# Rounding the high parts of the expert weights on ScalarE, expert by expert, and semaphores in place of three drains on GpSimd

## The chip, the cores and the metric

The kernel runs on the 8 cores of one Trainium2 chip. Each core is given its own rows; no core waits for another. The metric is the device time in microseconds, and it is that of the slowest core. Engine names in the profile: PE is TensorE (PEld its weight loads), DVE is VectorE, ACT is ScalarE, POOL is GpSimd, SP is SyncE. A q behind a name is the engine's instruction queue or sequencer.

## What is computed

The reference joins four layers. An image part (4 x 512 tokens) goes through four small attentions; a text part (4 x 77 tokens) is gathered from an embedding table and goes through four transformer layers. Both then go through a linear attention with a residual, and through a second attention whose output y feeds eight experts. All experts are computed for all tokens, each weighted by a softmax gate:

```python
y = o.transpose(0, 2, 1, 3).reshape(b, n, d) @ Wo
gate = jax.nn.softmax(y @ gate_W + gate_b, axis=-1)
hid = jax.nn.gelu(jnp.einsum('bnd,edf->bnef', y, W1) + b1)      # E = 8 experts, d = 128, f = 512
eo = jnp.einsum('bnef,efd->bned', hid, W2) + b2
out = jnp.einsum('bned,bne->bnd', eo, gate)
```

The text part starts with `x = item_emb[item_seq] + pos_emb`, then a layer norm, then the attention of layer 0.

## The kernel before

Two cores share one of the four batch elements: each computes its image and text keys in full, and 64 of every 128 image rows and 39 of the 77 text rows of the last stages, 295 rows in all (padded to 296 columns). Every engine has one program, written out by hand. `image_steps`, `text_steps` and `expert_steps` list the steps; `run` merges them for each engine: a step of the text chain stands behind as many image steps of that engine as its table `TEXT_AFTER` says, and the expert steps come last. An engine takes part in a step only if it has a function of that name, so the list of steps fixes each engine's own order, and between engines there are only semaphores. TensorE's steps can have matmuls on a tile `warm` ahead of them that compute nothing needed (`KEEP_WARM`).

The start. SyncE issues the loads in the order of the code: the token weights and image, constants, `pos`, the first text weights, the first row vectors, `pad` (the text mask), `txt_b1` (the text bias), `mix`; it then waits for the gather and issues the rest. GpSimd clears tiles, waits for the token indices, and issues the gather of the 77 text rows into `tx` (L467), on its own DMA queue. Behind that it clears `tv` and all of `tones`, drains (L473), sets two quarters of `tones` to one (L474, L475), and clears further tiles up to L482. Its next steps are `text_mask` (L541 to L544: waits for `pad` and the constants, makes `identb` and the additive mask `tmaskb`, with a drain between the two operations on `pad`) and `text_bias` (L548 to L551: waits for `txt_b1`, splits it into `b1_high` and `b1_low`, makes `picked`, with a drain ahead of the subtraction). Only then comes `t_turn1` of layer 0: `tx_res` (L569), and `tx_rs` (L486), the reciprocal root of the variance of each text row, which waits for VectorE's `tx_ve` (L1377). VectorE's `tx_n` (L1445) needs `tx_rs`; TensorE's turn of `tx_n` (L609) needs `tx_n` and opens the text layer. TensorE's turn of `nmax` (`max_rows`, L609), the row maxima of the image attention, stands a little behind it in TensorE's order.

The expert stage. W1 and y are split into a high part, rounded to fp32r, and a low part, the rest, also fp32r. Expert 0 is computed in fp32. For experts 1 to 7, `up(e)` on TensorE is four blocks f of three matmuls (w1_high with y_high, w1_high with y_low, w1_low with y_high) of 296 columns each; the whole step waits for `w1_split` >= e. ScalarE's `up(e)` is one Gelu (L1259) per block. `spread(e)` multiplies the gate out, VectorE's `gate_hidden(e)` (L1571) scales the Gelus by it, and `down(e)` is four matmuls in fp32 (each shows as two). TensorE's order around expert e is up(e+1), spread(e+1), down(e), up(e+2). `w1_low` has room for all experts, `w1_high` for three.

Both parts are made by GpSimd: `split(e)` copies `w1` to `w1_high` (L528), drains, and subtracts (L530). split(1) stands ahead of `y` (the same split of y, L534 and L536), the others follow in a row behind it: split(2) once the gate is through, split(e) for e > 3 once up(e-2) has used the buffer.

Of the kernel before, what the change touches and what calls it, by code (L numbers as in the profile page):

```python
# [18 lines left out]
ALU = mybir.AluOpType  # L19
# [108 lines left out]

def expert_steps():

    steps = [("split", 1), ("gate", 0), ("y", 0), ("gate_split", 0), ("up", 0), ("up", 1), ("gate_turn", 0)]
    steps += [("split", e) for e in range(2, E)]
    for e in range(E):
        if e >= 1 and e + 1 < E:
            steps += [("up", e + 1), ("spread", e + 1)]
        if e >= 1:
            steps.append(("gate_hidden", e))
        steps.append(("down", e))
        if e == 0:
            steps += [("spread", 0), ("spread", 1)]  # L140
        steps.append(("gate_out", e))
    return steps + [("finish", 0)]
# [42 lines left out]
def fusion_kernel(nc, A, out_img, out_txt):  # L185
    ctx = ExitStack()
    with ctx:
# [196 lines left out]
        for n in ("""in_tok in_tokv in_const in_masks in_idx in_pos in_pad in_mix in_b1 in_cols in_rows0 in_rows in_txth0 in_txtw0 in_txtw1 in_txtw2 in_txtw3 in_lin in_ffn in_w1 in_w2 warm_ready embedded  # L384
                  zeroed prepared b1_split
                  projected qk_high k_spread v_copied qk_ready score max_done row_full row_done st_full exp_done pv_full tok_out
                  tok_stat lin_rate lin_norm lt_full lt_done kq_full lin_exp lk_done lq_done v_full v_done kt_full kt_done qbd a_full masked o_full on_done
                  state_full sbd ot_full ot_done y_lin resid f_rate f_norm
                  ft_full ft_done kv_full kv_done q_full q_bd q_sq ssq_full rq_done k_sq k_rate k_norm fkt_full fkt_done
                  fs_full f_max f_exp f_prob fpt_full fpt_done fo_full fo_done y_full y_done w1_split y_split wo_done gate_w_full gate_w_done   # L390
                  g_full g_shift g_exp g_ready gt_full gt_done gs_full gs_done up_full gelu down_full res_full res_done hid_gated gs_used acc_done fin_full fin_done fin_copied stored
                  t_sum t_stat t_rate t_norm t_res t_n1 t_h1 t_kv t_q t_qs t_ks t_vs t_s t_sh t_e t_pt t_pTa t_pTb t_pv t_ctx  t_o t_n2 t_h2 t_f1 t_g t_f2
                         x_pe x_act x_dve x_pool""").split():
            S[n] = ctx.enter_context(nc.semaphore(n))
# [61 lines left out]
        def _(pool):  # L456
# [12 lines left out]
                in_offset=bass.IndirectOffsetOnAxis(ap=tok_idx[:, 0:1].bitcast(U32), axis=0),  # L469
            ).then_inc(S["embedded"], 16)  # L470
            pool.memset(tv[:, :, :], 0.0)
            pool.memset(tones[:, :, :], 0.0)
            pool.drain()  # L473
            pool.memset(tones[:, 0, 0:HD], 1.0)  # L474
            pool.memset(tones[:, 1, HD:2 * HD], 1.0)  # L475
            pool.memset(xv[:, :, LV:LVA], 1.0)
# [40 lines left out]
                power(rq[:, :], rq[:, :], TT).then_inc(S["rq_done"], 1)  # L517

            def split(e):
                if e == 1:  # L520
                    pool.wait_ge(S["f_prob"], TT)
                    pool.wait_ge(*x_at("dve", "probs"))
                    pool.wait_ge(S["in_w1"], 16 * E)
                if e == 2:
                    pool.wait_ge(S["g_ready"], 1)
                if e > 3:
                    pool.wait_ge(S["up_full"], EK * (e - 2))
                pool.tensor_copy(w1_high[:, e % 3, :], w1[:, e, :])  # L528
                pool.drain()
                pool.tensor_tensor(w1_low[:, e, :], w1[:, e, :], w1_high[:, e % 3, :].bitcast(F32), ALU.subtract).then_inc(S["w1_split"], 1)  # L530

            def y(_):
# [5 lines left out]
            def text_mask(_):  # L538
                pool.wait_ge(S["in_pad"], 16)
                pool.wait_ge(S["in_const"], 16)  # L540
                pool.tensor_copy(identb[:, :], ident)  # L541
                pool.tensor_scalar(pad[:, :], pad[:, :], 0.0, NEG, ALU.is_equal, ALU.mult)
                pool.drain()
                pool.tensor_tensor(tmaskb[:, :], pad[:, :], const("tmask", TXT, TXT), ALU.add).then_inc(S["prepared"], 1)  # L544

            def text_bias(_):
                pool.wait_ge(S["in_b1"], 16)
                pool.tensor_copy(b1_high[:, :], txt_b1[:, :])  # L548
                pool.tensor_copy(picked[:, :, :], ident[:, 0:KT * LAYERS].unsqueeze(2).broadcast_to([P, KT * LAYERS, TXT]))  # L549
                pool.drain()  # L550
                pool.tensor_tensor(b1_low[:, :], txt_b1[:, :], b1_high[:, :].bitcast(F32), ALU.subtract).then_inc(S["b1_split"], 1)  # L551

            def prepare(_):
# [585 lines left out]
        def _(act):  # L1139
# [10 lines left out]
            def project(_):  # L1150
# [12 lines left out]
                for a in (2, 3):  # L1163
                    part = slice(32 * a, 32 * (a + 1))
                    copy(kbd[part, a, :], kT[part, :]).then_inc(S["k_spread"], 1)

            def turned(u):
                act.wait_ge(S["st_full"], u + 1)
                if u >= 3:
# [187 lines left out]
            def x_f_values(_):  # L1357
                act.wait_ge(*x_at("pe", "f_outputs"))
                copy(foT[:, NOWN:NROWS], ps[:, TA, 0:OWNT]).then_inc(S["x_act"], 1)

            run("scalar", dict(gate_weights=gate_weights, project=project, turned=turned, lin_turn=lin_turn, lin_keys=lin_keys, lin_values=lin_values, lin_turn_keys=lin_turn_keys,
                     lin_turn_out=lin_turn_out, f_turn=f_turn, f_kv=f_kv, f_query=f_query, turn_rows=turn_rows, f_turn_keys=f_turn_keys, f_scores=f_scores,
                     f_turn_probs=f_turn_probs, gate=gate, up=up, spread=spread, finish=finish, t_turn1=t_turn1, t_project=t_project,
                     t_shift_a=t_shift_a, t_shift_b=t_shift_b, t_turn_a=t_turn_a, t_turn2=t_turn2, t_up=t_up, x_turn=x_turn,
# [477 lines left out]
```

## Time and profile before

| | |
|---|---|
| median of 3 runs | 179.89 us (179.22 to 182.76) |
| profiled execution | 180.38 us |
| its slowest core (6), first to last instruction | 178.6 us |
| spans of the 8 cores | 175.4 to 178.6 us |
| TensorE busy, core 6 | 162.7 us (91%) |
| VectorE / ScalarE / GpSimd busy | 100.0 / 74.1 / 50.1 us |
| chain that ended last: TensorE / VectorE / ScalarE / GpSimd | 64% / 13% / 6% / 5% |

The page is of core 6. "Idle before" is the time in which an engine had nothing to run ahead of an instruction, and behind the arrow stands what ended it. In a timeline a row with xN is N instructions of one kind in a row, and its duration is that of all. "Issue" is idle time that ends with nothing the profile shows; a drain is such a time. The granted clock is that of TensorE: 1.0 is 2.4 GHz, 0.5 is 1.2 GHz, and a figure between them is a mean over both.

### The profile page before, as it was taken

Reading aid. Unit: us, or ns where it says so; the run is one execution under the profiler, and the core shown is the slowest. Engines: PE = TensorE matmul, PEld = TensorE weight load, DVE = VectorE, ACT = ScalarE, POOL = GpSimd, SP = SyncE. Lnnn points to the kernel's source line nnn. Section 1 sums busy time; section 2 is a strip of 40 time slices with the busy share of each in tenths; the row PEclk is TensorE's granted clock in tenths of the full one; section 3 lists DMA queues with packets and bytes.
Section 4 is the critical chain, followed back from the end, with each engine's and each line's share of the span. In section 5 each row is a group of like instructions: output and inputs, shape, how many; then the busy total and the mean of one; then the engine's idle time right before and its main releaser. Section 6 shows DMA issues by size and latency. Waiting matters only on the chain.

```text
span 178.6 us, 3187 instructions; the slowest of 8 cores (175.4 to 178.6 us)
## 1 busy us (share of the span) xinstructions
PE 162.7 (91%) x1168; PEld 124.7 (70%) x1174; DVE 100.0 (56%) x272; ACT 74.1 (41%) x162; POOL 50.1 (28%) x91
## 2 busy tenths in 40 slices
PE   7984999999999979799999996999889998999993
PEld 5652778987899645677677875656765587888881
DVE  3294767287642882634868455636565234866442
ACT  2250135845267545062321156541444295333430
POOL 7056002110073142201050524360120488451000
PEclk9999699999999999957999999999999999999999
DMA  5659998980000000000000000000000000000001
GB/s 129 123 154 260 331 305 199 358 299 29 0 6 2 0 0 0 4 0 0 2 4 0 4 0 0 0 0 4 0 2 4 0 0 0 0 4 0 2 0 34
DMA packets 5435, 10.06 MB, mean 56 GB/s; under 512 B 1171, under 2 KB 2260, under 8 KB 5420
## 3 DMA queue, kind: packets, MB, share of 16 engines
q1 hardware_dynamic: 5156, 9.78, 18.5%
q8 instruction: 9, 0.15, 0.4%
q10 hardware_dynamic: 232, 0.04, 0.3%
q0 software_dynamic: 32, 0.04, 0.1%
q14 instruction: 6, 0.05, 0.1%
HBM read 9.71 MB, written 0.15 MB: 55 GB/s over the span
## 4 chain that ended last, share of the span: by engine, by line
PE 64%; DVE 13%; issue 8%; ACT 6%; POOL 5%; DVEq 2%; POOLq 1%
PE ps L612 57%; PE ps L609 6%; ACT L1148 1%; DVE la L1464 1%; POOL tx_rs L486 1%; POOLq L473 1%; DVE nmax L1413 1%; DVE ts L1625 1%; DVE tok_o L1431 1%; POOL picked L549 1%; DVEq L1624 1%; DVE tx_n L1445 1%; DVE xl L1445 1%; DVE tnm L1623 1%; ACT fqbd L1211 1%
## 5 line engine op out<-in xcount | busy, mean ns | idle before, releaser
L612 PE MATMUL ps<-warm 128*128 128x252 bf16 (+2 forms) x114 | 22.3, 322 | 1.7 <-POOL warm L457 1.3
L1259 ACT ACTIVATE hid<-ps,cols 128x296 f32<-128x296 f32 x32 | 13.8, 506 | 11.0 <-PE ps L612 10.9
L612 PE MATMUL ps<-hid,w 128*128 128x296 f32 x64 | 17.2, 414 | 0.5 <-DVE hid L1571 0.5
L612 PEld LDWEIGHTS ps<-warm 128*128 128x128 bf16 x120 | 12.4, 110 | 7.3 <-issue 2.7
L612 PEld LDWEIGHTS ps<-v_tok,probT 128*128 128x128 f32 x128 | 15.9, 192 | 1.1 <-ACT probT L1171 0.8
L612 PE MATMUL ps<-v_tok,probT 128*128 128x65 f32 x128 | 16.3, 271 | 0.2 <-DVE tok_o L1431 0.2
L1571 DVE TENSOR_TENSOR hid<-ps,hid 128x296 f32<-128x296 f32 x28 | 11.1, 458 | 7.7 <-PE ps L612 7.4
L612 PEld LDWEIGHTS ps<-hid,w 128*128 128x128 f32 x64 | 11.7, 190 | 3.7 <-DVE hid L1571 0.7
L1171 ACT ACTIVATE probT<-ps 128x512 f32<-128x512 f32 x16 | 9.2, 590 | 10.7 <-PE ps L612 10.7
L1148 ACT ACT_TABLE_LOAD x9 | 11.5, 1283 | 0.2
L1413 DVE TENSOR_REDUCE nmax<-ps 128x1 f32<-128x512 f32 x16 | 10.7, 684 | 0.4 <-PE ps L612 0.3
L612 PE MATMUL ps<-y_high,w_high 128*128 128x296 f32 x28 | 9.7, 345 | 0.0
L575 POOL TENSOR_TENSOR tx_res<-tx,rows 77x128 f32<-77x128 f32 x4 | 1.8, 453 | 27.9 <-DVE tx L1647 27.9
L530 POOL TENSOR_TENSOR w_low<-w,w_high 128x512 fp32r<-128x512 f32 x7 | 8.9, 1277 | 1.0
L612 PEld LDWEIGHTS ps<-lv,la 128*128 128x128 f32 x64 | 8.2, 192 | 0.3
L612 PEld LDWEIGHTS ps<-thT,txt_w 128*128 128x128 f32 x48 | 7.5, 226 | 1.3 <-issue 0.8
L612 PE MATMUL ps<-y_high,w_low 128*128 128x296 f32 x28 | 8.4, 299 | 0.0
L612 PE MATMUL ps<-y_low,w_high 128*128 128x296 f32 x28 | 8.3, 298 | 0.0
L612 PE MATMUL ps<-kbd,qT 128*128 128x512 f32 x16 | 7.4, 482 | 0.7 <-DVE nmax L1413 0.7
L612 PE MATMUL ps<-thT,txt_w 128*128 128x77 f32 x48 | 7.8, 307 | 0.2 <-ACT thT L1301 0.2
L612 PE MATMUL ps<-lv,la 128*128 128x65 f32 x64 | 7.9, 269 | 0.0
L612 PE MATMUL ps<-q2T,kbd 128*128 128x256 f32 x32 | 7.7, 321 | 0.0
(312 smaller groups left out, 351.8 us busy)
## 6 DMA issues: line engine op xcount, KB each, us to landing
w<-in_w SPq DMA_DIRECT2D x16, 256.0 KB, 12.7
txt_w<-in_txt_w SPq DMA_DIRECT2D x3, 768.0 KB, 11.6
lin_w<-in_lin_w SPq DMA_DIRECT2D x1, 640.0 KB, 9.3
txt_w<-in_txt_w SPq DMA_DIRECT2D x1, 512.0 KB, 3.3
rows<-in_rows SPq DMA_DIRECT2D x1, 308.0 KB
ffn_w<-in_ffn_w SPq DMA_DIRECT2D x1, 260.0 KB, 10.9
tok_w<-in_tok_w SPq DMA_DIRECT2D x2, 128.0 KB, 3.5
xT<-in_xT SPq DMA_DIRECT2D x1, 256.0 KB, 2.9
```

Of the source, the lines that this page charges most:

```text
L473: pool.drain()
L486: return pool.tensor_tensor(dst, src, neghalf[0:rows_, 0:n], ALU.pow)
L530: pool.tensor_tensor(w1_low[:, e, :], w1[:, e, :], w1_high[:, e % 3, :].bitcast(F32), ALU.subtract).then_inc(S["w1_split"], 1)
L575: pool.tensor_tensor(tx_res[:, :], tx[:, :], row("b2", l), ALU.add).then_inc(S["t_res"], 1)
L609: return pe.transpose(dst, src, cst[0:rows_in, CONST["ident"]:CONST["ident"] + rows_in])
L612: return pe.matmul(dst, lhsT, rhs, start=start, stop=stop, skip_group_check=True)
L1148: act.activation(unused[:, k:k + 1], nothing[:, :], function)
L1171: act.activation(probT[:, u % 3, :, :, :], ps[:, 2 + u % 2, :].rearrange("p (k t l) -> p k t l", k=2, t=2), ACT.Exp, scale=DQ ** -0.5).the ...
L1259: act.activation(hid[:, e % 2, f, :], ps[:, (0, 1, TA, TB)[f], 0:NALL], ACT.Gelu_apprx_tanh, bias=col("eb", e * EK + f)).then_inc(S["gelu" ...
L1413: dve.tensor_reduce(nmax[:, i, c:c + 1], ps[:, u % 2, :], AX.X, ALU.max, negate=True).then_inc(S["max_done"], 1)
L1445: return dve.scalar_tensor_tensor(dst, x, mean, rate.broadcast_to([n, D]), ALU.subtract, ALU.mult)
L1571: dve.tensor_tensor(hid[:, e % 2, f, :], ps[:, 4 + e % 2, 0:NALL], hid[:, e % 2, f, :], ALU.mult).then_inc(S["hid_gated"], 1)
```

## The change

There are two parts. First, three drains of GpSimd go. The clearing of `tones` is divided into the quarters that the two ones do not touch, so that nothing need be waited for; in `text_mask` and `text_bias` the second operation waits for a semaphore that the first one raises. Second, `split` is divided: ScalarE has a step `split` that copies `w1` to `w1_high` and raises `w1_rounded`; GpSimd's `split` waits for that and subtracts. The places of `split` in the list of expert steps change.

```diff
@@ expert_steps
-    steps = [("split", 1), ("gate", 0), ("y", 0), ("gate_split", 0), ("up", 0), ("up", 1), ("gate_turn", 0)]
-    steps += [("split", e) for e in range(2, E)]
+    steps = [("split", 1), ("gate", 0), ("y", 0), ("gate_split", 0), ("up", 0), ("split", 2), ("up", 1), ("gate_turn", 0)]
     for e in range(E):
         if e >= 1 and e + 1 < E:
-            steps += [("up", e + 1), ("spread", e + 1)]
+            steps += [("up", e + 1), ("spread", e + 1)] + [("split", e + 2)] * (e + 2 < E)
@@ gpsimd
             pool.memset(tv[:, :, :], 0.0)
-            pool.memset(tones[:, :, :], 0.0)
-            pool.drain()
+            pool.memset(tones[:, 0, HD:2 * HD], 0.0)
+            pool.memset(tones[:, 1, 0:HD], 0.0)
             pool.memset(tones[:, 0, 0:HD], 1.0)
@@ gpsimd, split
-                if e == 1:
-                    pool.wait_ge(S["f_prob"], TT)
-                    pool.wait_ge(*x_at("dve", "probs"))
-                    pool.wait_ge(S["in_w1"], 16 * E)
                 if e == 2:
                     pool.wait_ge(S["g_ready"], 1)
-                if e > 3:
-                    pool.wait_ge(S["up_full"], EK * (e - 2))
-                pool.tensor_copy(w1_high[:, e % 3, :], w1[:, e, :])
-                pool.drain()
+                pool.wait_ge(S["w1_rounded"], e)
                 pool.tensor_tensor(w1_low[:, e, :], w1[:, e, :], w1_high[:, e % 3, :].bitcast(F32), ALU.subtract).then_inc(S["w1_split"], 1)
@@ gpsimd, text_mask
-                pool.tensor_scalar(pad[:, :], pad[:, :], 0.0, NEG, ALU.is_equal, ALU.mult)
-                pool.drain()
+                pool.tensor_scalar(pad[:, :], pad[:, :], 0.0, NEG, ALU.is_equal, ALU.mult).then_inc(S["pad_scaled"], 1)
+                pool.wait_ge(S["pad_scaled"], 1)
@@ gpsimd, text_bias
-                pool.tensor_copy(b1_high[:, :], txt_b1[:, :])
+                pool.tensor_copy(b1_high[:, :], txt_b1[:, :]).then_inc(S["b1_rounded"], 1)
                 pool.tensor_copy(picked[:, :, :], ident[:, 0:KT * LAYERS].unsqueeze(2).broadcast_to([P, KT * LAYERS, TXT]))
-                pool.drain()
+                pool.wait_ge(S["b1_rounded"], 1)
@@ scalar
+            def split(e):
+                if e == 1:
+                    act.wait_ge(S["in_w1"], 16 * E)
+                    act.wait_ge(S["f_prob"], TT)
+                    act.wait_ge(*x_at("dve", "probs"))
+                if e > 3:
+                    act.wait_ge(S["up_full"], EK * (e - 2))
+                copy(w1_high[:, e % 3, :], w1[:, e, :]).then_inc(S["w1_rounded"], 1)
```

ScalarE's order from the copy of the text's y input (`foT`) on, before the change; `lg` is the exp of the gate, `hid` the Gelus, here of experts 0 and 1 and then of all others:

```order
L1141 ACTIVATE foT<-ps 128x39
L1250 ACTIVATE lg<-lg 128x24
L1148 ACT_TABLE_LOAD
L1148 ACTIVATE unused<-nothing 1x1
L1259 ACTIVATE hid<-ps,cols 128x296 x8
L1141 ACTIVATE gate_b<-ps 128x296
L1259 ACTIVATE hid<-ps,cols 128x296 x24
```

The same stretch after the change, up to the Gelus of expert 4:

```order
L1133 ACTIVATE foT<-ps 128x39
L1133 ACTIVATE w1_high<-w1 128x512
L1251 ACTIVATE lg<-lg 128x24
L1140 ACT_TABLE_LOAD
L1140 ACTIVATE unused<-nothing 1x1
L1260 ACTIVATE hid<-ps,cols 128x296 x4
L1133 ACTIVATE w1_high<-w1 128x512
L1260 ACTIVATE hid<-ps,cols 128x296 x4
L1133 ACTIVATE gate_b<-ps 128x296
L1260 ACTIVATE hid<-ps,cols 128x296 x4
L1133 ACTIVATE w1_high<-w1 128x512
L1260 ACTIVATE hid<-ps,cols 128x296 x4
```

A copy to `w1_high` now stands ahead of the gate's exp (expert 1), behind the Gelus of expert 0 (expert 2) and, from expert 3 on, behind the four Gelus of the expert before it.

GpSimd's last steps before the change, from the last reciprocal root of the text part on:

```order
L486 TENSOR_TENSOR xrq<-xrq,neghalf 78x1
L528 CAST w1_high<-w1 128x512
L530 TENSOR_TENSOR w1_low<-w1,w1_high 128x512
L534 CAST y_high<-y_all 128x296
L536 TENSOR_TENSOR y_low<-y_all,y_high 128x296
L528 CAST w1_high<-w1 128x512
L530 TENSOR_TENSOR w1_low<-w1,w1_high 128x512
```

And after it, to the end of its program:

```order
L485 TENSOR_TENSOR xrq<-xrq,neghalf 78x1
L522 TENSOR_TENSOR w1_low<-w1,w1_high 128x512
L526 CAST y_high<-y_all 128x296
L528 TENSOR_TENSOR y_low<-y_all,y_high 128x296
L522 TENSOR_TENSOR w1_low<-w1,w1_high 128x512 x6
```

The copies are gone from GpSimd, and each subtraction now waits for ScalarE. TensorE's, VectorE's and SyncE's orders are the same as before.

## Rows read from the trace of the kernel before

**Rows 1.** Spans of the cores: span, mean granted TensorE clock.

```profile
core 3: 178.2 us, clock 0.968
core 4: 175.4 us, clock 1.000
...
core 6: 178.6 us, clock 0.969
```

**Rows 2.** Timeline, core 6, GpSimd, start: start, duration, engine, line, operation [idle before].

```profile
3.01 1.22 POOL L467 DMA_INDIRECT tx<-in_item_emb,tok_idx  x1 [0.79 <-DMA tok_idx<-in_tok_idx]
...
10.53 0.11 POOL L474 MEMSET tones<- 77x16 f32 x1 [5.88 <-issue]
...
11.98 0.28 POOL L541 CAST identb<-cst 128x128 bf16<-128x128 f32 x1
...
13.17 0.34 POOL L544 TENSOR_TENSOR tmaskb<-pad,cst 77x77 bf16<-77x77 f32 x1 [0.15 <-issue]
13.46 0.29 POOL L548 CAST b_high<-txt_b 128x128 fp32r<-128x128 f32 x1
...
15.88 0.58 POOL L486 TENSOR_TENSOR tx_rs<-tx_ve,neghalf 77x1 f32<-77x1 f32 x1
```

**Rows 3.** DMA issues: bytes each, microseconds from issue to landing.

```profile
txt_b<-in_txt_b SPq DMA_DIRECT2D x1, 64.0 KB, 6.4
...
tx<-in_item_emb,tok_idx POOLq DMA_INDIRECT x1, 7.4
```

**Rows 4.** Timeline, core 6, VectorE, start.

```profile
13.34 0.15 DVE L1377 TENSOR_SCALAR tx_ve<-tx_mv 77x1 f32<-77x1 f32 x1
...
16.49 0.35 DVE L1445 SCALAR_TENSOR_TENSOR tx_n<-tx,tx_mv,tx_rs 77x128 f32<-77x128 f32 x1 [2.40 <-POOL tx_rs L486]
```

**Rows 5.** Timeline, core 6, TensorE: the start, then near 73 us.

```profile
14.24 0.47 PE L612 MATMUL ps<-kbd,qT 128*128 128x512 f32 x1 [0.17 <-DVE nmax L1413]
16.90 0.28 PE L609 MATMUL ps<-cst,tx_n 77*128 77x77 f32 x1 [2.19 <-DVE tx_n L1445]
...
23.97 0.44 PE L609 MATMUL ps<-cst,nmax 128*128 128x128 f32 x2 [0.43 <-DVE nmax L1413]
...
73.31 0.44 PE L612 MATMUL ps<-txt_w,tcT 128*77 128x128 f32 x2 [0.89 <-DVE tcT L1643]
```

**Rows 6.** Windows, core 6: busy time by engine, then TensorE's granted clock, DMA share, GB/s.

```profile
17.00:19.00 2.00, 2.00 (x13) 1.81 (x14) 1.45 (x3) 0.42 (x1) 0.00 (x0) 0.57 0.77 250
...
78.00:80.00 2.00, 2.00 (x9) 1.71 (x10) 0.00 (x0) 0.88 (x4) 0.00 (x0) 0.50 0.00 0
```

**Rows 7.** Timeline, core 4, TensorE, start.

```profile
17.42 0.28 PE L609 MATMUL ps<-cst,tx_n 77*128 77x77 f32 x1 [2.30 <-DVE tx_n L1445]
...
23.39 0.44 PE L609 MATMUL ps<-cst,nmax 128*128 128x128 f32 x2 [0.43 <-DVE nmax L1413]
```

**Rows 8.** Timeline, core 6, TensorE, experts 3 and 4, first matmul.

```profile
153.65 0.52 PE L612 MATMUL ps<-y_high,w_high 128*128 128x296 f32 x1
...
157.41 0.52 PE L612 MATMUL ps<-y_high,w_high 128*128 128x296 f32 x1
```

**Rows 9.** Timeline, core 6, GpSimd, expert stage.

```profile
143.04 0.43 POOL L534 CAST y_high<-y_all 128x296 fp32r<-128x296 f32 x1 [2.35 <-DVE y_all L1538]
...
160.25 1.27 POOL L530 TENSOR_TENSOR w_low<-w,w_high 128x512 fp32r<-128x512 f32 x1
```

**Rows 10.** Timeline, core 6, SyncE's DMA queue, start.

```profile
4.26 0.35 SPq L421 DMA_DIRECT2D txt_b<-in_txt_b  x1
```

**Rows 11.** Timeline, core 6, ScalarE, expert stage.

```profile
142.39 0.22 ACT L1250 ACTIVATE lg<-lg 128x24 f32<-128x24 f32 x1 [1.46 <-DVE lg L1545]
...
149.96 1.73 ACT L1259 ACTIVATE hid<-ps,cols 128x296 f32<-128x296 f32 x4
...
158.24 1.73 ACT L1259 ACTIVATE hid<-ps,cols 128x296 f32<-128x296 f32 x4 [2.03 <-PE ps L612]
```

**Rows 12.** Groups by line and form, ScalarE: shapes, count, busy us, mean ns.

```profile
L1141 ACT ACTIVATE kbd<-kT 32x512 fp32r<-32x512 f32 x2 | 1.3, 626 | 0.8 <-DVE kT L1398 0.7
```

More of the change, by code:

```diff
@@ L389, in fusion_kernel @@
                   ft_full ft_done kv_full kv_done q_full q_bd q_sq ssq_full rq_done k_sq k_rate k_norm fkt_full fkt_done
-                  fs_full f_max f_exp f_prob fpt_full fpt_done fo_full fo_done y_full y_done w1_split y_split wo_done gate_w_full gate_w_done
+                  pad_scaled b1_rounded fs_full f_max f_exp f_prob fpt_full fpt_done fo_full fo_done y_full y_done w1_rounded w1_split y_split wo_done gate_w_full gate_w_done
                   g_full g_shift g_exp g_ready gt_full gt_done gs_full gs_done up_full gelu down_full res_full res_done hid_gated gs_used acc_done fin_full fin_done fin_copied stored
@@ L1359, in x_f_values @@
                 copy(foT[:, NOWN:NROWS], ps[:, TA, 0:OWNT]).then_inc(S["x_act"], 1)
-            run("scalar", dict(gate_weights=gate_weights, project=project, turned=turned, lin_turn=lin_turn, lin_keys=lin_keys, lin_values=lin_values, lin_turn_keys=lin_turn_keys,
+            run("scalar", dict(split=split, gate_weights=gate_weights, project=project, turned=turned, lin_turn=lin_turn, lin_keys=lin_keys, lin_values=lin_values, lin_turn_keys=lin_turn_keys,
                      lin_turn_out=lin_turn_out, f_turn=f_turn, f_kv=f_kv, f_query=f_query, turn_rows=turn_rows, f_turn_keys=f_turn_keys, f_scores=f_scores,
```

## The prediction

> **What bounds the kernel now.** I read the spans of the cores first. They differ by 3.2 us between core 4 (175.4) and core 6 (178.6), and they go with the granted clock of TensorE: 1.000 on core 4, 0.968 and 0.969 on cores 3 and 6 [rows 1]. The profiled execution took 180.38 us, its slowest core 178.6, so 1.8 us lie outside that span. The time is the slowest core's: a term counts in full only if all cores have it.
>
> Then I read core 6 engine by engine. TensorE runs one fixed order and is nearly always busy, so a step ahead of it that gets shorter moves everything behind it, and a wait put in front of it does too. Two stretches are touched.
>
> The first is the start. GpSimd issues the gather at 3.01 and then stands idle for 5.88 us, up to 10.53 [rows 2]. The gather needs 7.4 us to land [rows 3], so it lands at 10.41: the first drain of the change waits for that landing, 0.12 us behind it. After it GpSimd works without a pause from 10.53 to the first row rate tx_rs, which ends at 15.88 + 0.58 = 16.46 [rows 2]. VectorE's tx_n starts 0.03 us later, after 2.40 us of idling, though its input tx_ve was done at 13.34 + 0.15 = 13.49 [rows 4]. TensorE's turn of tx_n follows at 16.90, after 2.19 us without work, so it had been free since 14.71 [rows 5]. This idle time has an aftermath: between 17 and 19 us core 6 is granted 0.57 of the clock, a mix of the two levels 1.2 and 2.4 GHz [rows 6]. Core 4 idles as long (2.30 us) and keeps its clock. From the turn of tx_n to the turn of nmax it needs 23.39 - 17.42 = 5.97 us [rows 7], core 6 needs 23.97 - 16.90 = 7.07 [rows 5]. The lost clock costs 1.10 us there.
>
> The second is the expert stage. TensorE does an expert in 157.41 - 153.65 = 3.76 us [rows 8], packed; GpSimd has each pair of high and low parts ready long before. The low part for expert 7 ends at 160.25 + 1.27 = 161.52 [rows 9], while TensorE reaches that expert three periods after 157.41, near 168.7.
>
> The rest of the span is not touched. One thing in it matters: at 73.31 TensorE comes out of a wait of 0.89 us [rows 5], and behind it core 6 falls to a granted 0.50, all at 1.2 GHz, at 78 to 80 us [rows 6]. From the turn of nmax on core 6 takes 178.6 - 23.97 = 154.63 us and core 4 175.4 - 23.39 = 152.01: this second loss costs 2.6 us.
>
> **The change part by part.**
>
> *The drains.* Without the first drain the ten memsets behind it follow at 4.65 instead of 10.53. They take 11.98 - 10.53 = 1.45 us [rows 2], the divided tones one more memset of about 0.1, so GpSimd is free near 6.2. It next waits for the loads of pad and of the text bias. The bias lands at 4.26 + 6.4 = 10.66 [rows 3, 10]; pad is issued one ahead of it on the same queue and has no landing in the trace. From the bias to the end of tx_rs GpSimd needs 16.46 - 13.46 = 3.00 us [rows 2], which gives 13.66, earlier than the 14.10 that tx_ve allows (13.49 + 0.03 + 0.58). From pad it needs 16.46 - 11.98 = 4.48, less 0.25 for the two small drains, of which one shows as 0.15 [rows 2]. So pad costs nothing if it lands before 9.9. Bounds: nothing lost at the good end (tx_n at 14.13, and the turn at 14.71 where TensorE comes free: 2.19 us earlier); pad as late as the bias, 10.66, gives tx_rs at 14.9 and a gain of 1.6; pad only just before its use at 11.98 leaves 0.3. I take 2.2, since pad is issued ahead of the bias and is a small load.
>
> TensorE then no longer idles before the turn, and I expect it to keep its clock, so core 6 needs the 5.97 us of core 4: 1.1 more. The bounds for this are 0 and 1.1. The start gives 3.3 on a core like 6 and 2.2 on one like 4. The two small drains that became semaphore waits are inside this sum. What moves up behind the start (the waits of layer 1 and later on their weights) has its data: the loads are issued behind the gather's landing, which does not move.
>
> A rule on the drain speaks against this term. The Trainium skill (PSUM — Partial Sum Buffer, "Engine vs sequencer instructions") says that a drain waits for the engine to go fully idle. Read narrowly, GpSimd was idle once the memsets had ended at 4.65, and taking the drain out would give about 0.15; the sum would then be 183.3. The row decides: this drain ended with the gather's landing.
>
> *The first split.* ScalarE now copies expert 1's high part behind foT and ahead of the gate's exp. There it was idle for 1.46 us up to 142.39 [rows 11], and the copy is 0.63 by the nearest row, a 512-column copy from SBUF into fp32r [rows 12]. It ends near 141.6, the low part (1.27) near 142.9, and GpSimd's next piece of work, the copy of y, started at 143.04 because it waited for y [rows 9]. It costs nothing; the cover is about 0.2 us, and without it the first half-precise matmuls would be late by the excess.
>
> *The later splits.* This is the price. Before, GpSimd ran up to two experts ahead. Now ScalarE's copy for expert e+1 stands behind the four Gelus of expert e, and the low part waits for that copy. For expert 5 on the old times: the Gelus of expert 4 end at 158.24 + 1.73 = 159.97 [rows 11]; copy 0.63 to 160.60; handover 0.03; low part 1.27 to 161.90; handover, 161.93. TensorE would have come to expert 5 at 157.41 + 3.76 = 161.17. It waits 0.76. The wait repeats, since the chain starts from the matmuls it has itself delayed: the period becomes 3.76 + 0.76 = 4.5 us. Experts 4, 5, 6 and 7 pay it. Expert 3 does not: its chain starts at 149.96 + 1.73 = 151.69 [rows 11] and is through at 153.65, just when TensorE arrived [rows 8]. Experts 1 and 2 have their high parts before and between the first Gelus. So 4 x 0.76 = 3.0. Bounds: if ScalarE lets the copy overlap the last Gelu by 0.1, 2.6; if each handover costs 0.06 more and expert 3 is caught too, 3.6. I take 3.1. While TensorE waits, its queue holds the whole next expert; VectorE's gating has its input and is not late for anything else.
>
> *The sum.* -3.3 + 3.1 = -0.2 on core 6: 180.38 becomes 180.2. The profiled execution is 0.5 above the median of the three runs (179.89), so 179.7 as a median. If core 6 loses no clock at 73 us in the new run, it is 2.6 faster and a core like 4 sets the end: 175.4 - 2.2 + 3.1 + 1.8 = 178.1.
>
> **The rivals.** *A: the expert chain stays hidden* (ScalarE's copy slips in early, or GpSimd is quicker than 1.27). Then only the start counts: 179.7 - 3.1 = 176.6. Against it stand three durations in a row with no slack between them; for it, only that each margin is under a microsecond.
>
> *B: the start gives little*, since pad or another load takes the drain's place. The start then gives 0.3 and no clock: 180.4 - 0.3 + 3.1 - 0.5 = 182.7. For it: the landing of pad is not in the trace. Against it: the bias issued behind pad lands at 10.66.
>
> *C: the new waits cost the clock*, which ends on the slow side. Four waits of 0.76 us, one per expert, are close to the 0.89 us behind which cores 3 and 6 fell to 1.2 GHz while six cores did not. One such fall costs 2.6: 182.3. It decides from the second fall on the same core: 184.9, slower by over 2%. Against it: between the waits TensorE is packed with 296-column matmuls, unlike the stretch before 73 us. The Trainium skill (TensorE: Matmul & The Clock Gate, "A second HAM failure mode") tells of a kernel whose short idle times between groups of matmuls made the clock swing; here the trace shows such a fall behind 0.89 us on two cores of eight.
>
> **How the numbers follow.** My forecast, both terms real and nearly cancelling, has 0.62; A 0.10; B 0.12; C 0.16 (0.12 with one fall, 0.04 with two). The likeliest is 179.7, and its own range is 177.6 (no late fall, the cheap bound of the chain) to 181.0. The range of all: below 177.0 lies most of A (0.08), above 182.6 half of B (0.06) and the second fall (0.04), together 0.18, so 177.0 to 182.6. Two per cent, which is what a measurement of this kernel can tell from no change, is 3.6 us: faster means below 176.3 (the fast half of A, 0.06), slower above 183.5 (two falls and the tail of B, 0.08), so no change 0.86.
>
> **What would show it.** In the new profile GpSimd should run its memsets from 4.65 and idle ahead of pad or the bias instead; tx_n should start near 14.1 and TensorE's turn of tx_n without an idle time; the granted clock from 17 to 22 us should be 1.0. In the expert stage TensorE should wait 0.7 to 0.8 us four times for w1_low, with a period near 4.5 us, and expert 3 hardly. It is wrong if tx_n still starts after 16 (B), if the period stays 3.76 (A), or if the granted clock of the slowest core falls after 150 us (C).

## The result and the profile after

The changed kernel takes 182.51 us (median of 5 runs, 182.01 to 183.19) where the kernel before, run beside it, takes 179.84 (179.22 to 182.76): a ratio of 1.015 (1.010 to 1.020). It is slower by less than two per cent. The forecast was 179.7. The ratio compares runs in which neither die ends over 1% behind the other, which one core with a long clock fall can cause, so where that matters below the median over all runs stands beside it.

The profiled execution takes 182.03 us, its slowest core 180.2 against 178.6. The spans, to be held against [rows 1]:

```profile
core 0: 174.7 us, clock 1.000
core 1: 174.4 us, clock 1.000
core 2: 176.5 us, clock 1.000
core 3: 180.2 us, clock 0.971
core 4: 174.5 us, clock 1.000
core 5: 175.1 us, clock 0.999
core 6: 178.5 us, clock 0.981
core 7: 175.6 us, clock 0.996
```

Six cores end between 174.4 and 176.5 us, where before the eight ended between 175.4 and 178.6; one is slower than any before. In all five runs the slowest core is one whose clock stands at 0.971 or 0.972.

The timeline of core 3, start. GpSimd (answers to [rows 2]):

```profile
3.20 1.22 POOL L466 DMA_INDIRECT tx<-in_item_emb,tok_idx  x1 [0.98 <-DMA tok_idx<-in_tok_idx]
...
4.68 0.12 POOL L471 MEMSET tones<- 77x16 f32 x1
...
10.90 0.29 POOL L533 CAST identb<-cst 128x128 bf16<-128x128 f32 x1 [4.64 <-DMA pad<-in_pad]
...
14.54 0.58 POOL L485 TENSOR_TENSOR tx_rs<-tx_ve,neghalf 77x1 f32<-77x1 f32 x1
```

The drain's 5.88 us are gone, but GpSimd now idles 4.64 us until `pad` lands, just ahead of 10.90. From there to `tx_rs` it works without a pause. TensorE on the same core, at the start, near 71 us and at three later landmarks (answers to [rows 5]):

```profile
15.56 0.29 PE L601 MATMUL ps<-cst,tx_n 77*128 77x77 f32 x1 [1.35 <-DVE tx_n L1446]
...
21.54 0.44 PE L601 MATMUL ps<-cst,nmax 128*128 128x128 f32 x2 [0.43 <-DVE nmax L1414]
...
65.41 0.60 PE L601 MATMUL ps<-cst,lk 128*128 128x128 f32 x4
...
70.87 0.69 PE L604 MATMUL ps<-txt_w,tcT 128*77 128x128 f32 x2 [0.89 <-DVE tcT L1644]
...
144.06 0.52 PE L604 MATMUL ps<-y_high,w_high 128*128 128x296 f32 x1
...
176.70 0.67 PE L601 MATMUL ps<-cst,acc 128*128 128x128 f32 x3 [0.39 <-DVE acc L1590]
```

The same landmarks on core 3 before the change:

```profile
16.41 0.29 PE L609 MATMUL ps<-cst,tx_n 77*128 77x77 f32 x1 [1.96 <-DVE tx_n L1445]
...
23.49 0.44 PE L609 MATMUL ps<-cst,nmax 128*128 128x128 f32 x2 [0.43 <-DVE nmax L1413]
...
67.37 0.60 PE L609 MATMUL ps<-cst,lk 128*128 128x128 f32 x4
...
144.38 0.52 PE L612 MATMUL ps<-y_high,w_high 128*128 128x296 f32 x1
...
174.69 0.68 PE L609 MATMUL ps<-cst,acc 128*128 128x128 f32 x3 [0.38 <-DVE acc L1589]
```

From the turn of `tx_n` to that of `nmax` there are 5.98 us, and all eight cores show 5.97 or 5.98, so the early clock loss is gone in this run. The wait of 0.89 us for `tcT` is what it was. Windows of core 3 (answer to [rows 6]; the third column from the right is the granted clock):

```profile
17.00:19.00 2.00, 1.92 (x11) 1.11 (x10) 2.00 (x5) 0.49 (x2) 0.00 (x0) 1.00 1.00 333
70.00:71.00 1.00, 0.13 (x1) 0.13 (x2) 0.74 (x2) 0.00 (x0) 0.00 (x0) 0.96 0.00 0
...
75.00:80.00 5.00, 5.00 (x25) 3.23 (x23) 1.67 (x4) 3.19 (x5) 0.00 (x0) 0.50 0.00 0
80.00:81.00 1.00, 1.00 (x4) 0.40 (x3) 0.28 (x1) 0.63 (x2) 0.00 (x0) 0.50 0.00 0
81.00:82.00 1.00, 1.00 (x11) 1.00 (x9) 0.94 (x1) 0.00 (x0) 0.00 (x0) 0.92 0.00 0
```

The clock is 1.0 at 17 to 19 us, and then falls to 1.2 GHz from 71 to 81 us. The page's own line shows it as the one dent:

```profile
PEclk9999999999999998559999999999999999999999
```

Two landmarks of TensorE enclose the fall: the turn of `lk` just ahead of it and the first y_high matmul far behind it. They are 74.4 us apart on a core that keeps its clock, 78.65 on core 3 and 77.03 on core 6. So the fall costs 4.2 us on core 3 and 2.6 on core 6; before, it cost 2.6 on cores 3 and 6. The expectations below use a nearer landmark, the turn of `lo`, which stands 11.11 us behind `lk` on a core that keeps its clock. Measured up to there the same falls cost 4.1, 2.5 and 2.4 us, and the rest of each lies behind `lo`.

The expert stage on core 3 (answers to [rows 8, 9, 11]), TensorE's first matmul of experts 4 and 5, then ScalarE and GpSimd:

```profile
157.19 0.41 PE L604 MATMUL ps<-y_high,w_high 128*128 128x296 f32 x1 [0.34 <-POOL w_low L522]
...
161.56 0.41 PE L604 MATMUL ps<-y_high,w_high 128*128 128x296 f32 x1 [0.34 <-POOL w_low L522]
...
153.54 1.74 ACT L1260 ACTIVATE hid<-ps,cols 128x296 f32<-128x296 f32 x4 [2.17 <-PE ps L604]
155.17 0.62 ACT L1133 ACTIVATE w_high<-w 128x512 fp32r<-128x512 f32 x1
...
155.87 1.27 POOL L522 TENSOR_TENSOR w_low<-w,w_high 128x512 fp32r<-128x512 f32 x1 [3.15 <-ACT w_high L1133]
```

The period is 161.56 - 157.19 = 4.37 us instead of 3.76, four times. (Of these 0.61 us only 0.34 show as idle time, since without a wait the first matmul starts before the row of the eight matmuls ahead of it ends.) The stage, from the first y_high matmul to the turn of `acc`, takes 32.64 us instead of 30.31. Four times 0.61 is 2.44; 0.10 of it comes back in VectorE's add into `acc`, which takes 0.47 us instead of 0.57.

Added up on core 3, against the same core before: -0.85 (turn of `tx_n` at 15.56 instead of 16.41), -1.10 (early clock loss), +1.64 (late fall, 78.65 instead of 77.01 from `lk` to the first y_high matmul), +2.33 (expert stage) = +2.02; the spans show 180.2 - 178.2 = 2.0. Against the slowest core before (178.6) 1.6 are left.

### The profile page after: what moved, and what is told of

The parts are those of the page before. It is cut to its first block, busy times and chain, and to the rows that moved or that the text cites. A ratio compares the mean times of both kernels' runs of the same rounds, so it can differ in the third digit from the quotient of the medians.

```text
span 180.2 us, 3185 instructions; the slowest of 8 cores (174.4 to 180.2 us)
## 1 busy us (share of the span) xinstructions
PE 164.6 (91%) x1174; PEld 124.7 (69%) x1174; DVE 99.8 (55%) x272; ACT 77.9 (43%) x169; POOL 45.8 (25%) x85
## 4 chain that ended last, share of the span: by engine, by line
PE 53%; DVE 14%; ACT 12%; issue 7%; POOL 5%; DMA 4%; DVEq 2%; SPq 2%; POOLq 1%; ACTq 0%
PE ps L604 47%; PE ps L601 6%; DMA pad<-in_pad 4%; ACT hid L1260 3%; ACT L1140 3%; POOL w_low L522 2%; SPq L420 2%; DVE nmax L1414 1%; DVE la L1465 1%; DVE tkbd L1612 1%; POOL tx_rs L485 1%; ACT w_high L1133 1%; DVE ts L1626 1%; DVEq L1625 1%; DVE tok_o L1432 1%
## 5 line engine op out<-in xcount | busy, mean ns | idle before, releaser
L604 PE MATMUL ps<-warm 128*128 128x252 bf16 (+2 forms) x120 | 23.8, 322 | 1.3 <-POOL warm L456 1.3
L1140 ACT ACT_TABLE_LOAD x9 | 11.5, 1283 | 0.2
L604 PE MATMUL ps<-y_high,w_high 128*128 128x296 f32 x28 | 9.1, 327 | 1.3 <-POOL w_low L522 1.3
L604 PEld LDWEIGHTS ps<-lv,la 128*128 128x128 f32 x64 | 9.8, 227 | 0.3
L604 PE MATMUL ps<-lv,la 128*128 128x65 f32 x64 | 9.5, 304 | 0.0
L604 PEld LDWEIGHTS ps<-thT,txt_w 128*128 128x128 f32 x48 | 7.0, 215 | 1.4 <-issue 0.8
L604 PEld LDWEIGHTS ps<-y_high,w_high 128*128 128x128 f32 x28 | 5.3, 188 | 3.4 <-POOL w_low L522 3.2
```

The costliest lines, as they stand in the source:

```text
L604: return pe.matmul(dst, lhsT, rhs, start=start, stop=stop, skip_group_check=True)
L1140: act.activation(unused[:, k:k + 1], nothing[:, :], function)
```

## The experiments

**The two halves apart.** The drains alone: the changed kernel with the split of before (GpSimd copies, drains and subtracts) and the list of expert steps of before.

> Only the three drains of the start are gone; GpSimd still makes w1_high and w1_low as in the kernel before. Theory A (the start gains about 3.4 us of TensorE on the mean core and 2 us on a late one, as the traces of before and after show; the late clock fall behind TensorE's wait for tcT then takes about 4 us on the core that has it, where it took 2.4 us before; the expert stage costs 2.3 us with the new split and nothing here): the four waits for w1_low are gone, the stage from the first y_high,w_high to cst,acc is 30.3 us again, the fall of about 4 us stays on one or two cores, and the time is 182.5 - 2.3 = 180.2 us (179.8 to 180.6). Theory B (the late fall is as long as it was, and the 4 us belong to the new split only): 182.5 - 2.3 - 1.7 = 178.5 us. Theory C (the start gives the slowest core nothing, all of the loss is the split): 179.8 us with falls of 2.4 us.

Measured: 0.991 (0.987 to 0.996), 179.57 us; expert stage 30.3 us on all cores. Core 7 sets the time, with a fall of 4.06 us up to `lo`:

```profile
71.00:80.00 9.00, 9.00 (x42) 6.68 (x41) 3.01 (x9) 3.55 (x5) 0.99 (x2) 0.50 0.00 0
```

The length of the fall is A's, though the time is 0.6 us below A's 180.2 and just outside its range. B falls, since the fall is long without the new split. C's 179.8 is near, but C had falls of 2.4 us and no gain for the slowest core, and the ratio is below one (before stood at 180.76 beside it). The other half, with the three drains put back:

> Only the split moves to ScalarE; the drains of the start stand as in the kernel before, and so the clock loss at 17 to 22 us. Theories A and B: the stage from the first y_high,w_high to cst,acc is 32.6 us instead of 30.3, the late fall is 2.4 us as before, and the time is 179.8 + 2.3 = 182.2 us. Theory C (a slower expert stage only shows where the start is early): 179.8 us.

Measured: 1.014 (1.008 to 1.020), 182.29 us, stage 32.6 us, early losses of 1.1 to 2.1 us on three cores. The split alone is worth +2.5 us; C falls. No core of this trace has the late fall. Then the whole change once more:

> The changed kernel once more, beside the other kernels of this call. If its two halves add (the drains alone -0.9%, the split alone +1.4%, measured beside each other): ratio 1.005 (0.998 to 1.012). If they do not add, since the late fall of 4 us shows more often where both stand: 1.015 (1.010 to 1.020) as at the first measurement. In the trace the stage from the first y_high,w_high to cst,acc at 32.6 us and no clock loss at 17 to 22 us either way.

Measured: 181.45 us over all twelve runs, 179.61 before, 1.010. The ratio is 0.994 (0.991 to 0.998), below both expectations, but it rests on the four runs in which no core's clock is under 0.98: 177.7, 178.1, 179.2 and 179.4. In the other eight, one core stands at 0.971 or 0.972 and at 179.5 to 180.5 us while the rest end by 178.1. The one core of this trace that fell lost 3.94 us up to `lo`. So the change makes most cores faster, and in most runs the time is set by the one that falls.

**Filling the wait ahead of the fall.** In the changed kernel, then in the kernel before:

```diff
 KEEP_WARM = {
 ...
-    ('x_f_turn_probs', 0): 1, ('x_f_values', 0): 4, ('gate', 0): 1, ('up', 0): 4
+    ('x_f_turn_probs', 0): 1, ('x_f_values', 0): 4, ('gate', 0): 1, ('up', 0): 4, ('t_out', 2): 8
```

> The changed kernel, with eight products of 128x256 on the tile warm ahead of TensorE's wait for tcT (step t_out 2), about 0.85 us that fill the wait of 0.89 us. Theory A (the late fall comes of that wait and sets the slowest core): no core falls to half clock at 70 to 82 us, cst,lk to cst,lo is 11.1 to 11.2 us on all eight, the slowest core is a late starter of 176.5 to 177 us span, and the time is 178.4 us (178 to 179). Rival (the fall comes of something else and only starts there): it starts there or at the next wait anyway, 182.5 us. If the fill is longer than the wait, up to 0.3 us are added to either.

> The kernel before, with the same eight products ahead of the wait for tcT. Theory A: no late fall; cores 3 and 6 lose their 2.4 us, and the core that starts latest sets the time, whose cst,acc stood 0.7 us ahead of the slowest core's: 179.1 us (178.6 to 179.5). Rival (the fall does not come of that wait): 179.8 us, with 2.4 us of fall on cores 3 and 6.

Measured: 178.54 us, 0.990 (0.986 to 0.994), and 179.32 us, 0.990 (0.986 to 0.994). The timeline of core 3 with the fill in the changed kernel, and its window:

```profile
69.04 1.04 PE L604 MATMUL ps<-warm 128*128 128x512 bf16 x4
69.91 0.38 PE L604 MATMUL ps<-txt_w,cols 128*77 128x128 f32 x2
70.37 0.44 PE L604 MATMUL ps<-txt_w,tcT 128*77 128x128 f32 x2
```

```profile
73.00:80.00 7.00, 6.94 (x54) 5.62 (x55) 4.06 (x11) 3.69 (x6) 1.00 (x2) 1.00 0.00 0
```

The wait is gone and so is the fall: in seven runs, 56 core spans, none has a clock under 0.98, and `lk` to `lo` is 11.11 or 11.12 us on all cores. Work that computes nothing turned the same change from +1.5% (+1.0% over all runs of the second measurement) into -1.0%. Both fills came out within 0.25 us of what was expected. Measured beside each other with the fill, the kernel after and the one before differ by 0.8 us, within the intervals of their ratios: without the late fall the two halves of the change nearly cancel, as the prediction had it.

**Is the fall longer because the early loss is gone?** The idle time ahead of the turn of `tx_n` was filled in the kernel before (`('t_turn1', 0): 18`), nothing else changed:

> The kernel before with its drains and its split, and with 18 products of 128x256 on the tile warm ahead of TensorE's turn of tx_n (step t_turn1 0), some 1.9 us that fill the idle 2.2 us there, so that the clock does not fall at 17 to 22 us while no work of the start moves. Theory A (the late fall is longer where the early one is missing: 3.5 us of clock loss in all on the slowest core with both, 4.1 us with the late one alone): cst,tx_n to the next nmax is 5.97 us on the eight cores, the late fall on the cores that have it is 4.1 us instead of 2.4, and the time is within 0.8 us of before (ratio 0.999 to 1.005). Theory B (the late fall's length does not hang on the early one): it stays at 2.4 us, and the slowest core gains the 1.1 us of the early loss: ratio 0.993 to 0.995.

Measured: 0.999 (0.993 to 1.005), medians 181.18 and 181.35. The early loss is gone on all cores (5.92 to 5.97 us), and the time is the same; 22 of 96 core spans have a clock under 0.984. That fits A, but the interval touches B. So traces of the kernel before and of the filled one were taken, to see lengths beside early losses:

> The kernel before, another trace. Theory A (the fall is shorter on a core that lost clock at 17 to 22 us): each core with a fall behind tcT shows cst,lk to cst,lo of 13.4 to 13.6 us, 11.1 us + 2.4, beside an early loss of 1.1 or 2.2 us. Theory B (its length does not hang on the early loss): falls of about 4 us, 15 us from cst,lk to cst,lo, stand on cores with an early loss, or falls of 2.4 us on cores without.

> The kernel before once more, for the same count of falls and lengths: theory A 2.4 us on every core that has an early loss, theory B either length.

> The kernel before with the idle time ahead of the turn of tx_n filled by 18 products, nothing moved, so that no core loses clock at 17 to 22 us. Theory A: a core with a fall behind tcT shows 15 us from cst,lk to cst,lo, a fall of 4 us. Theory B: 2.4 us falls among them.

> The same once more: theory A 4 us on each core that falls, theory B either length.

The first had one fall of 2.4 us up to `lo` (core 2), on a core without an early loss; the third none; the fourth one of 2.4 (core 7), no early loss. The second shows a long one on core 6, in the unchanged kernel:

```profile
16.94 0.29 PE L609 MATMUL ps<-cst,tx_n 77*128 77x77 f32 x1 [2.79 <-DVE tx_n L1445]
...
72.29 0.45 PE L612 MATMUL ps<-txt_w,tcT 128*77 128x128 f32 x2 [0.89 <-DVE tcT L1643]
```

```profile
17.00:19.00 2.00, 2.00 (x16) 1.57 (x16) 1.87 (x4) 0.75 (x3) 0.00 (x0) 1.00 0.99 291
70.00:73.00 3.00, 2.11 (x37) 1.68 (x32) 2.39 (x5) 0.00 (x0) 0.43 (x1) 1.00 0.00 0
73.00:75.00 2.00, 2.00 (x14) 2.00 (x14) 1.03 (x5) 0.00 (x0) 0.99 (x2) 0.66 0.00 0
75.00:83.00 8.00, 7.78 (x35) 5.44 (x35) 2.99 (x5) 3.81 (x6) 0.00 (x0) 0.50 0.00 0
```

The core idled 2.79 us, kept its clock at 17 to 19 us, and fell later for 4.2 us (2.9 before `lo`, 1.3 behind it). Both lengths stand on cores without an early loss, so A falls as it was put: the kernel before has long falls too, and they need no change. B is not fully shown, as only two falls (cores 3 and 6 of [rows 1]) stand on cores with an early loss, both short; and whether the change makes long falls more frequent is not shown. In the same trace the four cores with an early loss of 1.9 to 2.2 us end at 177.4 to 178.4 us, close behind the fallen core's 179.2. That fits the unchanged time of the filled kernel: many cores were nearly as late, so taking one loss away left another in its place. No run shows it by itself.

**The place of the copy.** ScalarE's copy for expert e+2 ahead of the Gelus of e+1:

```diff
-            steps += [("up", e + 1), ("spread", e + 1)] + [("split", e + 2)] * (e + 2 < E)
+            steps += [("split", e + 2)] * (e + 2 < E) + [("up", e + 1), ("spread", e + 1)]
```

> The changed kernel, with ScalarE's rounding of W1 listed one place earlier: the copy for expert e+2 stands ahead of the Gelus of expert e+1 instead of behind them. Theory (the 2.3 us of the expert stage are TensorE's waits for a w1_low that comes late because the copy stands behind the Gelus): the stage from the first y_high,w_high to cst,acc falls from 32.6 to 30.3 us, the late clock fall of some 4 us stays on one or two cores, and the time is 182.5 - 2.3 = 180.2 us, that of the kernel with the three drains alone (179.6). Rival (a copy of 1.3 us between Gelus costs the same wherever it stands, as the Gelus then come late for TensorE's down products): the stage stays at 32 to 32.6 us, 182 us.

> The changed kernel with both edits: the copy for expert e+2 ahead of the Gelus of e+1, and the eight products ahead of the wait for tcT. If the copy one place earlier takes the waits for w1_low away: 178.5 - 2.3 = 176.2 us (175.7 to 176.9), the expert stage at 30.3 us. If the copy costs the same anywhere: 178.5 us.

Measured without the fill: 181.08 us, 1.004 (0.998 to 1.009), stage 31.22 to 31.25 us, between the theory's 30.3 and the rival's 32. The period is 3.76 us again, so the four waits are gone, but a new one stands in front, at the first `hid,w` of the stage (core 3, TensorE):

```profile
148.38 2.26 PE L604 MATMUL ps<-hid,w 128*128 128x296 f32 x8 [1.41 <-DVE hid L1572]
```

What is late is VectorE. Its add into `acc`, which reads two tiles from SBUF and stands ahead of `hid`, takes 1.49 us on all cores, where it takes 0.47 in the changed kernel and 0.56 to 0.59 before (there a subtraction of GpSimd ended 0.25 us into it on core 3). GpSimd's subtraction, moved up, starts just ahead of it:

```profile
146.23 1.49 DVE L1582 TENSOR_TENSOR acc<-acc,resT 128x295 f32<-128x295 f32 x1
...
146.12 1.28 POOL L522 TENSOR_TENSOR w_low<-w,w_high 128x512 fp32r<-128x512 f32 x1 [2.66 <-ACT w_high L1133]
```

With the fill as well: 0.990 (0.984 to 0.995), 179.99 us over all twelve runs, 177.1 to 179.8 in the six behind the ratio. That is above both expectations, 176.2 and 178.5. In ten of the twelve runs two or more cores stand at a clock under 0.975 although the fill is in. No core of the trace has the late fall, but two are granted 0.81 from 153 us on. The one run in which every core kept 0.997 or more took 177.12, the 176.2 expected plus the 0.9 left in the stage. Whether these 0.9 us are that meeting or the copy's own time was tried with the copy ahead from expert 4 on only (and with the fill, and with `pad` loaded early, which is shown below):

```diff
-            steps += [("up", e + 1), ("spread", e + 1)] + [("split", e + 2)] * (e + 2 < E)
+            steps += [("split", e + 2)] * (2 <= e < E - 2) + [("up", e + 1), ("spread", e + 1)] + [("split", 3)] * (e == 1)
```

> The changed kernel with the copy for expert e+2 ahead of the Gelus of e+1 from expert 4 on only (the one for expert 3 stays behind the Gelus of expert 2), the eight products ahead of the wait for tcT, and the load of pad ahead of the text weights. Theory 1 (the 0.9 us left in the stage are VectorE's add into acc, held while GpSimd subtracts): the add takes 0.47 to 0.59 us, the stage 30.3 to 30.4 us, and the time is that of the fastest kernel so far, 175.1 us (174.6 to 175.8). Theory 2 (a copy between Gelus costs ScalarE's time wherever it stands): stage 31.2 us, 176.0 us.

Measured: the add takes 0.47 us on all cores, the stage 30.20 to 30.21 us, the time **174.80 us, 0.975 (0.970 to 0.981)**, with a clock of 0.997 or more on every core of six runs. The add on core 3:

```profile
144.72 0.47 DVE L1582 TENSOR_TENSOR acc<-acc,resT 128x295 f32<-128x295 f32 x1
```

Theory 1 holds: the copies on ScalarE cost nothing when nothing meets the add and no low part that TensorE waits for stands behind Gelus.

**Adding the gains.** The drains gone, the old split, the fill ahead of `tcT`; then `pad` loaded ahead of the text weights and row vectors; then ten fill products ahead of the turn of `tx_n` as well; and the kernel before with both fills:

```diff
             load("in_pos", pos[:, :], A["pos"])
+            load("in_pad", pad[:, :], A["pad"].partition_broadcast(TXT))
             load("in_txth0", txt_w[:, 0, 0:4 * D], A["txt_w"][0][:, 0:4 * D])
             load("in_rows0", rows[:, 0:ROW_STEP], A["rows"][:, 0:ROW_STEP].partition_broadcast(TXT))
-            load("in_pad", pad[:, :], A["pad"].partition_broadcast(TXT))
```

> The three drains gone, the old split on GpSimd, and the eight products of 128x256 ahead of TensorE's wait for tcT. If start, expert stage and late fall add: 178.5 us (the changed kernel with these products) less the 2.3 us of the new split = 176.2 us (175.7 to 176.9), slowest span about 174.3 us, no clock fall at 70 to 82 us on any core. If they do not add (a later wait of TensorE takes the fall over): 178 us or more.

> The three drains gone, the old split, eight products ahead of the wait for tcT, and the load of pad issued ahead of txt_w and rows instead of behind them. Theory (GpSimd's work ahead of tx_rs now starts when pad lands, 10.9 to 11.4 us on the late cores against 8.4 to 9 us on the early ones): identb starts by 9 us on all cores, tx_n is turned at 14 to 15.3 us instead of 15 to 16.4, hardly a core loses clock at 17 to 22 us, and the time is 1 to 1.5 us below the same kernel without the move (177.3): 175.8 to 176.5 us. Rival (another load or the gather lands late in its place, or VectorE's order holds tx_n): 177.3 us.

> As the kernel with pad first, and ten products of 128x256 (1.07 us) ahead of TensorE's turn of tx_n as well. If a core still idles there for over a microsecond, its early clock loss of 1.1 us goes: 175.5 to 176.3 us. If TensorE no longer waits there, the products only delay the turn by up to 1.07 us: 176.5 to 177.3 us.

> The kernel before, drains and all, with 18 products ahead of the turn of tx_n and eight ahead of the wait for tcT: both clock losses filled, no other work moved. If the two losses are what separates the slowest core from the rest: no clock below 0.98 on any core but for disturbed ones, slowest span about 176 us, 177.7 us (177.3 to 178.3), that is 1.3 to 1.9% below before; and the drains themselves are then worth only what the kernel without them and with the second fill lies below it, some 0.4 us. Rival (the drains' shift is what counts): 179.3 us, as with the second fill alone.

Measured, each against before: 0.982 (0.976 to 0.989), 177.7 us; **0.972 (0.968 to 0.976), 175.09 us**; 0.979 (0.974 to 0.983), 175.95; 0.989 (0.984 to 0.994), 178.22. The first stands between its two expectations, 176.2 and 178, so the gains add only in part. The second is 0.7 us below its range. The third loses 0.9 us to the second: TensorE did not idle ahead of the turn, and the products delay it. The fourth is within its range, but no better against before than the fill ahead of `tcT` alone (0.990), and one core of its trace still lost 1.2 us early. With `pad` first, core 3's GpSimd:

```profile
6.64 0.29 POOL L541 CAST identb<-cst 128x128 bf16<-128x128 f32 x1 [0.38 <-DMA pad<-in_pad]
...
10.92 0.29 POOL L548 CAST b_high<-txt_b 128x128 fp32r<-128x128 f32 x1 [2.94 <-DMA txt_b<-in_txt_b]
...
13.87 0.59 POOL L486 TENSOR_TENSOR tx_rs<-tx_ve,neghalf 77x1 f32<-77x1 f32 x1 [0.41 <-DVE tx_ve L1386]
```

`identb` starts at 6.5 to 9.2 us on the eight cores, against 8.4 to 11.5 in the changed kernel. `tx_rs` now waits for VectorE's `tx_ve`, as the prediction's good end had it; the turn is at 13.8 to 15.1 us on seven cores, and no core loses clock. With either split, then, the two small edits (the fill, `pad` first) and a stage of 30.2 to 30.3 us give 174.8 to 175.1 us, 2.5 to 2.8% below before. These two kernels were not run beside each other.

## Why the prediction was wrong

*"The rest of the span is not touched", with the late loss left at 2.6 us.* This step failed. The fall behind the wait for `tcT` costs either 2.6 us, as the prediction had read it, or 4.2, and which core gets it differs from run to run. The prediction followed core 6 as if the same core had the early loss, the late fall and the gain of the start. The run's slowest core is whichever has fallen long. Of the four falls in the three traces of the kernel before, two stand on cores that had lost no clock early, and such a core has no 1.1 us to get back: held against the fallen core 6 of the later trace (179.2 us), core 3 after has its turn 1.4 us earlier and pays 2.3, which leaves +0.9, to its 180.2. Why the fall was the long one on core 3 in this run stays open.

*The start, -3.3 us.* Right on average, wrong on the core that counts. The turn of `tx_n` and the early loss together give 1.9 to 5.0 us by core, 3.4 in the mean, but 1.95 on core 3. There "pad costs nothing if it lands before 9.9" decided, and `pad` landed just ahead of 10.9, as rival B said it might. The bound with `pad` as late as the bias (10.66, a gain of 1.6) was the nearest; the turn came 0.85 us earlier on core 3 and 1.3 on core 6, where 2.2 had been taken. The reason given, a small load issued ahead of the bias, was the weak point.
*No clock loss at 17 to 22 us, 1.1 us.* Right on all eight cores of both traces of the change. It did not have to come so: with the drains alone gone, three of eight cores still lost 1.0 to 1.2 us there (see the last section). And filling the idle time of the kernel before, which took this loss away, left its time the same.

*The expert stage, +3.1 us.* The mechanism was right: four waits for `w1_low` at experts 4 to 7, expert 3 none, period up. The size was 2.33 us, since the period is 4.37 and not 4.5. From an expert's first matmul to the end of its Gelus there are 159.64 - 157.19 = 2.45 us, where 2.56 were taken from [rows 8, 11], as the first matmul behind a wait shows 0.41 us and not 0.52; and from there to the next expert 1.92 instead of 1.96, as the copy starts 0.11 us before the last Gelu's end (155.17 against 155.28). The add into `acc` gave 0.10 back. The bound of 2.6 had the second and not the first.

*The first split at no cost, the clock kept in the expert stage.* Both right: core 3 keeps 1.0 in it. Rival C named the clock as what could go wrong, at the wrong place.

*The first drain ended with the gather's landing.* Right: without it the memsets run from 4.68, and in all 24 core traces of the kernel before the memset behind the drain starts about 0.15 us after the gather's landing. The Trainium skill (PSUM — Partial Sum Buffer, "Engine vs sequencer instructions") has a drain wait for the engine to be fully idle; here that took in the gather that the engine had issued.

Put together: -1.95 instead of -3.3, +1.64 instead of 0, +2.33 instead of 3.1 give +2.02 on core 3 where -0.2 was forecast. 182.51 lies just inside the upper end, 182.6, that rivals B and C had set. C's number for one fall, 182.3, is near by luck: no new wait cost clock.

## What to carry to other kernels

The time of an eight-core program is that of the worst core of each run, so a loss that visits one core at random must be priced as there in most runs, and gains on other cores count little until it is removed; look for it in the granted clock of every core, not of the profiled one alone. A wait of under a microsecond ahead of which little else is wrong can be worth as much as the edits around it (0.990 for the fill alone, 0.991 for the drains alone): try filling it before moving work. When work of GpSimd is moved, look for VectorE's operations with two SBUF inputs that it comes to stand beside. And when a drain or wait is taken out, find the landing of the next load that the engine needs, and if it has none in the trace, issue that load early in the same change.

## What the runs showed of the hardware

A wait of 0.89 us, the same on every core, is followed by 6.8 or 10.2 us at 1.2 GHz on none, one or two cores of eight, beginning at once (70.92 us on core 3) or up to two microseconds later. The length goes with the beginning: in the eleven traced falls the six long ones began 0.05 to 1.34 us behind the start of the matmul that had waited and cost 4.2 us, the five short ones 1.80 to 2.04 behind it and cost 2.6. That the idle wait is its condition is shown by the fills; what picks the core and the beginning stays open. An idle time of 2.79 us ahead of the turn of `tx_n` left one core's clock whole and one of 1.95 cost another 1.1 us, so length alone does not decide.

VectorE's add into `acc` was held for a microsecond beside a GpSimd subtraction, on 16 of 16 cores in two traces, and not once where nothing stood beside it (0.47 us on all cores of the change). The Trainium skill (SBUF — State Buffer, "Who interferes with whom") says why: a VectorE instruction with two SBUF inputs needs a port that GpSimd also reads through, and the one that comes second is blocked until the other ends. The traces agree in the place; 1.49 us is 146.23 to 147.72, and the subtraction ended at 147.40. The same shows at the start, where GpSimd's `picked` can come to stand beside VectorE's add of `pos`: 0.29 to 0.38 us on all cores in the shown trace of before, 0.96 to 1.99 on seven cores with the three drains alone gone. Whether they meet differs by trace: the first trace of the change has at most 0.70, its second 0.86 to 1.92 on five cores, and a later one of before 0.80 to 1.58 on five. Core 6 with the drains alone gone, VectorE, GpSimd and TensorE:

```profile
12.44 1.79 DVE L1396 TENSOR_TENSOR tx<-tx,pos 77x128 f32<-77x128 f32 x1
...
12.45 1.22 POOL L549 CAST picked<-cst 128x1232 fp32r<-128x1232 f32 x1
...
15.83 0.47 PE L612 MATMUL ps<-kbd,qT 128*128 128x512 f32 x1 [1.67 <-DVE nmax L1422]
```

The prediction did not see this meeting. It reaches TensorE, whose next `kbd,qT` matmul waits for `nmax` behind the add: 1.67 us here, 0.83 to 1.87 on the seven cores. The three cores that waited longest (1.67 to 1.87) are the three that lost 1.0 to 1.2 us of clock early. How much of this reaches the end of the kernel was not tried.

In one trace two cores of a die ran at 0.81 from 153 us on, neither of the two levels, while the other six kept 1.0 there.
